# Top-32 attention: scores issued behind the masked scores on TensorE, the outputs' turn one step later, two thresholds in one go on GpSimd

**Profiler page.** The page is one execution under the profiler, slowest core; times in us unless marked ns, Lnnn a source line. Parts: engine busy times, 40 slices in busy tenths (PEclk is TensorE's granted clock), DMA queues, the critical chain, the costliest instruction groups (busy, mean ns, idle before and its releaser), DMA issues. The chain is left out here.

```text
span 3005.1 us, 67654 instructions
## 1 busy us (share of the span) xinstructions
PE 2601.7 (87%) x18713; PEld 1627.6 (54%) x18713; DVE 2507.2 (83%) x18065; ACT 1839.2 (61%) x2372; POOL 1744.3 (58%) x3813
## 2 busy tenths in 40 slices
PE   7948999999999999999999999972645999999998
PEld 5513444444444444444444444432545999999998
DVE  6869999999999999999999999945645777776774
ACT  2228888888888888888888888850211222222222
POOL 2028888888888888888888888840260112111212
PEclk9969999999999999999999999985767999999999
DMA  6851112112112112112121121103332222232221
GB/s 202 255 156 37 28 37 63 28 37 64 28 39 62 28 43 57 28 47 54 28 50 50 28 53 47 28 1 65 118 105 97 69 71 70 57 73 56 57 45 18
DMA packets 110059, 186.10 MB, mean 62 GB/s; under 512 B 30064, under 2 KB 72304, under 8 KB 106608
## 3 DMA queue, kind: packets, MB, share of 16 engines
q1 hardware_dynamic: 90224, 150.28, 18.6%
q0 software_dynamic: 17920, 29.52, 4.7%
q10 hardware_dynamic: 1536, 1.99, 0.2%
HBM read 122.16 MB, written 61.64 MB: 61 GB/s over the span
## 5 line engine op out<-in xcount | busy, mean ns | idle before, releaser
L665 DVE MAX8 a_cand<-a_sc 128x8 f32<-128x43 f32 (+1 forms) x12288 | 1570.5, 194 | 84.5 <-ACT a_sc L604 84.4
L604 ACT COPY a_sc<-a_ps_s 128x1024 f32<-128x1024 f32 x512 | 520.7, 1017 | 167.8 <-PE a_ps_s L504 164.4
L615 ACT ACTIVATE a_pT<-a_ps_e 128x1024 f32<-128x1024 f32 x512 | 521.3, 1018 | 89.2 <-PE a_ps_e L525 86.1
L1606 POOL DMA_INDIRECT out<-e_y,e_xin x80 | 123.8, 1547 | 609.3 <-ACT e_y L1731 564.7
L521 PE MATMUL a_ps_e<-a_floor,a_onesb 128*128 128x384 bf16 x1024 | 335.6, 328 | 161.6 <-ACT a_pT L615 159.8
L597 ACT ACTIVATE a_side<-a_sc,a_next_under 128x1024 bf16<-128x1024 f32 x384 | 445.1, 1159 | 2.4 <-POOL a_next_under L762 2.4
L523 PE MATMUL a_ps_e<-a_big,a_side 128*128 128x128 bf16 x4096 | 394.4, 218 | 0.0
L523 PEld LDWEIGHTS a_ps_e<-a_big,a_side 128*128 128x128 bf16 x4096 | 313.3, 97 | 149.2 <-issue 0.6
L525 PE MATMUL a_ps_e<-a_qs,a_ks 99*128 99x512 bf16 x1024 | 390.8, 382 | 0.0
L1663 PE MATMUL e_ps_gu<-e_xh,e_wl 128*128 128x256 f32 x1280 | 361.9, 283 | 5.0 <-DVE e_xl L1742 5.0
L749 POOL TENSOR_SCALAR a_side<-a_sc,a_top 128x1024 bf16<-128x1024 f32 x128 | 364.8, 2850 | 0.0
(11 more groups left out here) (228 smaller groups left out, 5059.4 us busy)
## 6 DMA issues: line engine op xcount, KB each, us to landing
a_mask<-in_mask SPq DMA_DIRECT2D x32, 512.0 KB, 6.1
a_ks<-scr_k SPq DMA_DIRECT2D x32, 384.0 KB, 4.6
a_qs<-scr_q SPq DMA_DIRECT2D x192, 64.0 KB, 5.3
scr_disp<-a_blank SPq DMA_DIRECT2D x16, 650.0 KB, 7.3
e_xin<-scr_disp SPq DMA_DIRECT2D x40, 260.0 KB, 2.8
a_vs<-scr_v SPq DMA_DIRECT2D x32, 272.0 KB, 5.3
p_ctxT<-in_ctxT POOLq DMA_DIRECT2D x8, 1024.0 KB, 9.2
a_ks<-scr_k SPq DMA_DIRECT2D x32, 256.0 KB, 5.4
```

Source lines behind the costliest of these rows:

```text
L604: nc.scalar.copy(sc[:, T % SCORES, :], ps_s[:]).then_inc(copied, 1)
L615: nc.scalar.activation(pT[:, 2 * n:2 * n + 2, :].rearrange("p k q -> p (k q)"), ps_e[:], ACT.Exp).then_inc(expd, 1)
L665: ins = nc.vector.max(c[:, 8 + n:8 + n + 7 * CH + 1:CH], sc[:, T % SCORES, pl.cut[n]:pl.cut[n + 1]])
```

**Starting point.**

| what | value |
|---|---|
| time, median of 3 | 3003.98 us (3003.71 to 3006.16) |
| profiled execution, its own time | 3006.82 us |
| its span in the trace | 3005.1 us |
| busy over the span | PE 87%, DVE 83%, ACT 61%, POOL 58% |
| mean granted TensorE clock | 0.952 |
| 1000 to 1800 us (attention): granted clock | 1.00 |

**Task.**

```python
q = (query @ Wq.T + bq).reshape(Bn, Sq, H, DK).transpose(0, 2, 1, 3)
k = (key @ Wk.T + bk).reshape(Bn, -1, H, DK).transpose(0, 2, 1, 3)
v = (value @ Wv.T + bv).reshape(Bn, -1, H, DK).transpose(0, 2, 1, 3)
scores = jnp.einsum('bhqd,bhkd->bhqk', q, k) / jnp.asarray(np.sqrt(DK), (scores_dtype := q.dtype))
scores = jnp.where(mask[:, None] == 0, jnp.asarray(NEG, scores.dtype), scores)
vals, idx = jax.lax.top_k(scores, kk)          # kk = 32
p = jax.nn.softmax(vals, axis=-1)
vg = jnp.take_along_axis(v[:, :, None, :, :], idx[..., None], axis=3)
ctx = jnp.einsum('bhqk,bhqkd->bhqd', p, vg)
x = ctx.transpose(0, 2, 1, 3).reshape(Bn, Sq, Dm)
return x @ Wo.T + bo
...
x = x + jnp.tanh(g_xattn[0]) * _L0_xattn_ref(_layernorm(x, axis=-1), ctx_1024, ...)
x = x + jnp.tanh(g_ffn[0]) * _L0_ffn_ref(_layernorm(x, axis=-1), ...)
```

**Patch.** On TensorE, `scores(s + 2)` moves from the end of a step to directly behind `mark`. `turn_out` is called one step later (lag 16 in place of 15), in a step that has no `values`, and VectorE's use of its result, `invert` and `normalise`, moves a step later too (18 in place of 17). On GpSimd, the thresholds of the second and third tile of a head are worked out together when the third one's top 32 are there, with three instructions on two columns in place of twice two on one; the fourth tile keeps its two instructions. The first tile has no threshold of this kind.

```diff
@@ TensorE
                 if H is not None:
                     mark(H, n)
+                if s + 2 < NT:
+                    scores(s + 2)
                 if 0 <= s - 6 < NT:
                     count(s - 6)
...
-                H, n = head_at(s, 15)
+                H, n = head_at(s, 16)
                 if H is not None and n == 0:
                     turn_out(H)
-                if s + 2 < NT:
-                    scores(s + 2)
@@ VectorE
-                H, n = head_at(s, 17)
+                H, n = head_at(s, 18)
@@ GpSimd
             def step_under(T):
 
-                n = T // QT * REST + T % QT - OWN + 1
+                if T % QT == OWN:
+                    return
+                n = 1 if T % QT == QT - 1 else QT - 1 - OWN
                 pool.wait_ge(topped[1], T + 1)
-                last = top[:, T // TILES % 2, T % TILES, pl.TOPK - 1:pl.TOPK]
-                one = slice(T % 8, T % 8 + 1)
-                nc.gpsimd.tensor_scalar(gap[:, one], last, 1.0 + 2.0 ** -23, -2.0 ** -124, ALU.mult, ALU.add
-                                        ).then_inc(gap_set, 1)
-                pool.wait_ge(gap_set, n)
-                nc.gpsimd.tensor_scalar(next_under[:, one], last, 1.0 - 2.0 ** -24, gap[:, one], ALU.mult, ALU.min
-                                        ).then_inc(under_set, 1)
+                last = top[:, T // TILES % 2, T % TILES - n + 1:T % TILES + 1, pl.TOPK - 1]
+                part = slice(T % 8 - n + 1, T % 8 + 1)
+                if n == 1:
+                    nc.gpsimd.tensor_scalar(gap[:, part], last, 1.0 + 2.0 ** -23, -2.0 ** -124, ALU.mult, ALU.add
+                                            ).then_inc(gap_set, 2)
+                    pool.wait_ge(gap_set, 4 * (T // QT + 1))
+                    nc.gpsimd.tensor_scalar(next_under[:, part], last, 1.0 - 2.0 ** -24, gap[:, part], ALU.mult, ALU.min
+                                            ).then_inc(under_set, 1)
+                    return
+
+                nc.gpsimd.tensor_scalar(gap[:, part], last, 0.0, -1.5 * 2.0 ** -23, ALU.is_ge, ALU.mult).then_inc(gap_set, 1)
+                pool.wait_ge(gap_set, 4 * (T // QT) + 1)
+                nc.gpsimd.tensor_scalar(gap[:, part], gap[:, part], 1.0 + 2.0 ** -23, None, ALU.add).then_inc(gap_set, 1)
+                pool.wait_ge(gap_set, 4 * (T // QT) + 2)
+                nc.gpsimd.tensor_tensor(next_under[:, part], last, gap[:, part], ALU.mult).then_inc(under_set, n)
```

**Outcome.** The edit saved 2.5% of the run time.

With the change the kernel takes 2929.36 us (median; 2927.58 to 2931.32) against 3004.36 us: ratio 0.975, 95% interval 0.9733 to 0.9766, or 75 us less.

What follows compares the result with a forecast made beforehand. The prediction took VectorE's busy time as the floor; removing its 0.53 us wait a head over 128 heads gives 68 us at most, counted as 60: 3004 - 60 = 2944 us, range 2934 to 2972 us.

Steps and rivals of the forecast that it cites:

- The first limit: In the attention, VectorE waits 0.53 us a head for ScalarE's copy, whose scores stand behind values and turn of outputs.
- the 60 forecast: Gain over 128 heads from removing VectorE's wait: 68 us at most, counted as 60.
- Much more can't come, VectorE's busy time is the floor: In the attention VectorE is busy 769.78 of 800 us, so little gain beyond 60 to 68 us was thought possible.
- the term for VectorE's wait: VectorE's wait for the copy, 0.53 us a head, goes: head from 14.0 to about 13.5 us, 68 us at most.
- The deduction for ScalarE's odd jobs: ScalarE's mask and count, once an iteration, still catch a step now and then: 60 us counted instead of 68.
- GpSimd loses one instruction a head; it is not the limit: GpSimd, busy 674.95 of 800 us in the attention, gets lighter by one instruction a head; no gain counted for it.
- The turn of outputs a step later: On TensorE the turn moves to a step without values, out of the scores' way, evening out steps; no separate size.
- The way to the other side: Second tile's threshold 3.5 us later delays ScalarE's copy; VectorE waits 0.6 us more a head: 3081 us; slower, chance 0.05.

**Why the prediction was wrong, and where it was right.**

The main cause of the measured 75 us: the attention had three limits close behind one another, and the change removed the first two, so that VectorE now sets the pace. TensorE's order held a head of four tiles at 14.0 us, GpSimd's own work with the gaps between its instructions at 13.67 us, VectorE's own work at 13.37 us. The order alone brought 46 us (2958 us), the thresholds together another 29 us behind it.

| scores behind the masked scores | turn a step later | thresholds together | time, us | a head, us | limit |
|---|---|---|---|---|---|
| no | no | no | 3004 | 14.0 | TensorE's order |
| no | no | yes | 3009 | 14.0 | TensorE's order |
| no | yes | no | 2981 | 13.8 | TensorE's order, eased |
| yes | no | no | 2960 | 13.67 | GpSimd |
| yes | yes | no | 2958 | 13.67 | GpSimd |
| yes | yes | at the new place, with the old four instructions | 2947 | 13.51 | GpSimd |
| yes | no | yes | 2927 | 13.37 | VectorE |
| yes | yes | yes | 2929 | 13.37 | VectorE |

The heads are read in the profiled executions; the two at 13.67 us took 2966 us, 6 and 8 us more than their medians.

- **The first limit was read rightly.** The prediction said that once a head VectorE waits for ScalarE's copy, which waits for scores that stand behind the values and the turn of outputs. After the change VectorE has no such wait from 400 to 1700 us, and moving the scores alone removed it. But the prediction gave the whole gain to this, and alone it brought 46 us and not the 60 forecast.
- **"Much more can't come, VectorE's busy time is the floor": the term for VectorE's wait was mis-sized.** The prediction priced the wait at its idle time, 0.53 us a head, 68 us over 128 heads; the head fell by 0.63 us, from 14.0 to 13.37. A wait costs VectorE more than the idle that the trace shows. Back to back, its instructions' records overlap by about 0.09 us (three of 0.194 us take 0.40 us from the first's start to the last's end); at a wait that overlap is lost and counted as busy. The step with the wait was 4.05 us against 3.31 us beside it, 0.74 us more, for an idle of 0.64. VectorE's busy time a head was 769.78 x 124.5 / 7119 = 13.46 us with one wait a head and 13.37 with none; with the turn moved alone, and 1.4 shorter waits a head, it was 13.56. With the thresholds alone it stayed at 13.46, so the lighter GpSimd is not the reason. The Trainium skill (VectorE: DVE Perf Modes, "The DRAIN you can't avoid") says that a next operation doesn't start until the pipe is empty, and that one which isn't held starts earlier; in this trace the next record begins some 0.09 us before the one in front of it ends.
- **The deduction for ScalarE's odd jobs (8 us) was wrong.** No VectorE wait of that kind is left. These two, together some 20 us against an error of 15, are what put the time below the range. 128 x 0.63 = 80 us would even be a little more than the 75 measured; the first heads were nearer to the floor already (from 200 to 400 us, some 15 heads, VectorE was 197.27 us busy before).
- **"GpSimd loses one instruction a head; it is not the limit": a term put at nothing that was worth 29 us.** The sentence is true of the changed kernel, where GpSimd waits 0.50 us a head for VectorE, but only because the change made its work lighter. With TensorE's new order and the old thresholds the kernel took 2958 us, 29 us more than the whole change, with VectorE waiting for GpSimd 17.8 us in 1300. GpSimd was 87% busy there and had nothing left: the other 13%, 1.81 us a head, were gaps between its own instructions, some 0.09 us each. The kernel before gave a hint of it, 400 to 1700 us:

```profile
POOL a_gone_two L770 <- DVE a_top L676: 41.6, 71, 0.8
```

GpSimd's waits for VectorE came to 41.6 us in 93 heads, 0.45 us a head, so by this estimate it would be full at 14.0 - 0.45 = 13.55 us, above VectorE's 13.46; it was full at 13.67, 0.12 us a head slower still. The prediction took the busy share as the measure. The Trainium skill (Perfetto Trace Analysis, "Identifying the Most-Contended Engine") does so too for GpSimd; here 87% busy was a full engine, so the trace doesn't bear it out.

- **That the forecast came within 15 us is in part luck.** The step it counted on, TensorE's order, brought 14 us less than forecast, and the one it put at nothing brought 29.
- **What the thresholds are worth depends on the order.** Alone they gave no gain (3009 us); behind the new order, 29 us. About 11 of these came with the new place and 17 with the shorter work: at the new place with the old instructions the kernel took 2947 us. Why the place alone helps GpSimd stays open.
- **The turn of outputs a step later**, which the prediction counted as part of the remedy, is worth nothing behind the move of the scores: 2927 us without it, 2929 us with it. Alone it gave 23 us.
- **The way to the other side didn't come.** The prediction's rival was that the second tile's threshold, which comes a step later, holds up ScalarE and so VectorE. ScalarE does wait for it, 0.15 us a head, but VectorE has no wait left, so none of it reaches VectorE.

**What to carry to other kernels.**

Before pricing the removal of a wait, write down for every engine its pace without waits: the period less its waits for other engines, with the gaps between its own instructions left in. This is an estimate; here it came out 0.12 us low for GpSimd. The gain ends at the next of these paces, and a second change that is worth nothing alone can be worth a good deal behind the first (here 29 us). For the bottleneck engine, compare the length of a step with a wait to that of a step without one; here the idle shown was 0.10 us less than the difference.

**What the runs showed of the hardware.**

GpSimd can be full at 87% busy: 1.81 us of a head of 13.67 us stayed empty between its own instructions. Between an instruction and one that waits for it on the same engine the traces show 0.06 to 0.15 us, mostly 0.08 to 0.11; 0.08 to 0.10 us also stand before some instructions that don't wait for the one before, while others begin up to 0.06 us before it has ended.

A tensor_scalar with a constant second operand took 0.19 us on one column and 0.22 to 0.24 us on two, and the one with a per-row second operand 0.32 us on one. So a second column added 0.03 to 0.05 us, and three instructions (0.24, 0.22, 0.19 us) did the work of four (2 x 0.19 and 2 x 0.32).

A wait cost VectorE its idle time and about 0.1 us of busy time besides: 13.37 us busy a head without a wait, 13.46 with one.
